# A language-model tower on one core: the attention step of the tensor engine in another order, and the set-up's loads rearranged

## The chip, the core and the metric

The kernel runs on one core of one Trainium2 chip. A core has five engines, each with an instruction queue of its own: PE (TensorE, matrix products and transposes), DVE (VectorE), ACT (ScalarE), POOL (GpSimd) and SP (SyncE, which here only issues DMAs). They meet through semaphores. The metric is the device time of one execution in microseconds (us); less is better. "The profile" is one execution recorded instruction by instruction.

## The reference

Three stages follow each other on 8192 tokens of 256 channels: token features, one attention and mixture-of-experts layer, and one soft mixture of experts. The change touches the first two. Cut to what matters:

```python
# token features, B x S = 4 x 2048
token_embeds, base_pca = emb[input_ids], pca_lookup[input_ids]
pca_feat = window_sum(base_pca * mask, 3) / maximum(window_sum(mask, 3), 1)   # the counts
fused = concat([token_embeds, pca_feat @ proj_w + proj_b]) @ fus_w + fus_b
x = layernorm(fused) * ln_g + ln_b
# causal linear attention over chunks of 64, 16 heads of 16 channels
y = rmsnorm(x, norm1_scale)
q, k = phi(apply_rope(y @ Wq + bq)), phi(apply_rope(y @ Wk + bk))     # phi = elu + 1
v, g = y @ Wv + bv, sigmoid(y @ Wg + bg)
for each chunk:
    S = S + k.T @ v ;  Z = Z + k.sum(0)
    out = g * (q @ S) / (q @ Z + 1e-6)
x = x + out @ Wo + bo
# top-2 of 8 experts, capacity 1280 rows each
probs = softmax(rmsnorm(x, norm2_scale) @ router_W + router_b)
# rank of each token within its expert decides the row it is scattered to
```

## The kernel before, in words

`tower` runs six phases one after the other; each keeps its tensors in on-chip memory and ends with a meeting of all engines. Only `attention_phase` changes. It makes the token features, then handles 64 tiles of 128 tokens in a software pipeline written out by hand: in step i the engines work on tile a = i (embedding product `att_tok`, layer norm), a1 = i-1 (second layer norm `att_xln`, RMS norm, scaled rows `att_xa`), b = i-2 (projections `att_qk` and `att_vg`, rotary, phi), c = i-3 (running state `att_kv`, quotient `att_num`, `att_att`), d = i-4 (output projection `att_wo`, `att_x`), e = i-5 (rows `att_xr` for the router and the scatter). Routing is done per batch of 8 tiles (at the end of 4), a stage per step: logits, choice of the first and second expert, PICKED, RANKED (rank within the expert), PLACED, and then two indirect DMAs per tile by POOL, one tile per step (L613), from step 19 on.

Every engine takes its instructions strictly in the order of `step`. Nothing plans that order at run time; it is the order of the code, and each `wait_ge` in it holds back all that stands behind.

The names used below:

- Every product is kept exact by a split in a high and a low part. So `att_xa` is transposed by PE into the PSUM bank `p_xt` (L394), ACT copies it to `xaT_hi` (L507), DVE subtracts to get `xaT_lo` (L713), and one projection is a bias product (L425) and six products of 512 columns (three for each half of the channels, L132).
- The transposes of `att_xr` for the router (L454) use the bank `p_xt` too; ACT copies them to `xrT` (L543). The router's logits (L416, eight narrow products for two tiles, in every second step) go to `p_tok`; DVE reads them (L806) ahead of the rotary.
- The recurrence from tile to tile: on ACT the first norm `att_n` (L562), on POOL `h` (L625, L626), `rr2` and the residual (L632), then for the tile the second norm's factors (L585 to L587), on ACT `att_xln` (L531), its squares (L534), on POOL the root `rr1` (L580), on ACT `att_xa` (L539). Behind it on ACT stand `xrT` (L543), the two activations of phi (L549, L552), the copies of values and gates (L556, L557), and the next tile's `att_n`.
- The ranks of a batch (L472, L474) are written at the end of a PICKED step to `p_tok`, the bank that `att_tok` and the logits use:

```python
pe.wait_ge(S["picked"], bt + 1)
wait(pe, S["norm1"], min(a + 1, NT))
wait(pe, S["lcopy"], pairs_until(a))
```

- Set-up: SP issues the loads in the order of the code. The reciprocal window counts are made from the mask (`att_inv`, DVE L654 to L658), written to device memory (L302) and read back as rows over all tokens (`length`, "the counts' round trip"); DVE multiplies them in (L675); the feature rows are stored (8 DMAs) and come back as `att_feat` (L331). ACT and DVE wait for all loads that count on `loaded` before they split the weights (L494, L498) and the biases (L682 to L690); POOL makes the weights' low part (L575, L576) before its first norm.

## Time and profile before

| | before |
|---|---|
| median of 3 runs | 2874.78 us (2873.65 to 2882.76) |
| the profiled execution | 2882.05 us |
| its span, first to last instruction | 2880.4 us |
| set-up until the first `att_n` | 58.21 us |
| from there to the `att_n` of the last tile | 707.30 us |
| mean granted PE clock, share of full speed | 0.928 |

The span is what the rows below measure; the execution is 1.65 us longer. The five later phases take the time from about 830 us on and do not change.

### The profile page before, as it was taken

The page shows a single profiled execution, that of the slowest core. Times are in us where ns is not written, and L with a number is a line of the kernel's source. Part 1 is how long each engine was busy: PE and PEld are TensorE (multiplying, and loading weights), DVE is VectorE, ACT ScalarE, POOL GpSimd, SP SyncE. Part 2 cuts the span into 40 slices and gives each one's busy share as a digit, 9 for nine tenths or more (in the row PEclk, how much of TensorE's full clock was granted, in tenths as well). Part 3 has the DMA queues.
Part 4 walks back from the last instruction along what each step waited for, and adds up shares of the span by engine and source line. Part 5 has one row for each costly group of instructions (what it writes and reads, how often), then busy time and mean ns, then how long its engine had stood idle before and what let it go on. Part 6 is the DMA issues. An engine that isn't in the chain of part 4 may idle for free. (4 is left out here: it accounts for less than half of the span.)

```text
span 2880.4 us, 43733 instructions
## 1 busy us (share of the span) xinstructions
PE 2567.3 (89%) x14846; PEld 2034.4 (71%) x14846; DVE 2023.7 (70%) x3575; ACT 1208.2 (42%) x2386; POOL 1507.8 (52%) x1627
## 2 busy tenths in 40 slices
PE   2998888988849999993699999999997599999999
PEld 1666666666649999993466666666664289999999
DVE  4676666666646656653699999999985577777775
ACT  1565555554423333331334334343332155555554
POOL 2556666666632222211567766766753135555556
PEclk9998888888869999997799999999999599999999
DMA  6300000001022232211222322323323744443441
GB/s 164 107 5 18 25 23 20 13 14 41 12 62 79 72 106 72 84 39 57 84 100 103 110 101 103 112 98 103 106 81 104 251 160 133 141 138 132 132 137 55
DMA packets 169600, 251.70 MB, mean 87 GB/s; under 512 B 34149, under 2 KB 83971, under 8 KB 168747
## 3 DMA queue, kind: packets, MB, share of 16 engines
q1 hardware_dynamic: 153578, 213.45, 22.5%
q0 software_dynamic: 15488, 35.49, 4.2%
q8 instruction: 120, 1.97, 0.3%
q14 instruction: 94, 0.76, 0.1%
q10 hardware_dynamic: 320, 0.03, 0.0%
HBM read 142.12 MB, written 115.38 MB: 89 GB/s over the span
## 5 line engine op out<-in xcount | busy, mean ns | idle before, releaser
L1301 PE MATMUL disp_a<-disp_w,disp_xn 128*128 128x512 f32 x1024 | 460.1, 592 | 3.8 <-POOL disp_w L1385 3.8
L1781 POOL TENSOR_TENSOR comb_c_lo<-comb_cc,comb_c_hi 128x512 fp32r<-128x512 f32 x256 | 330.5, 1294 | 252.5 <-ACT comb_c_hi L1758 240.4
L1347 ACT ACTIVATE disp_w<-disp_w 128x1024 f32<-128x1024 f32 x128 | 135.7, 1061 | 491.0 <-DVE disp_w L1453 491.0
L1301 PEld LDWEIGHTS disp_a<-disp_w,disp_xn 128*128 128x128 f32 x1024 | 193.8, 189 | 200.6 <-issue 184.6
L1734 PE MATMUL comb_y<-all_hi,comb_c_hi 128*128 128x256 f32 x1024 | 298.1, 291 | 4.2 <-POOL comb_c_lo L1781 4.2
L1734 PE MATMUL comb_y<-all_hi,comb_c_lo 128*128 128x256 f32 x1024 | 290.4, 284 | 0.0
L1734 PE MATMUL comb_y<-all_lo,comb_c_hi 128*128 128x256 f32 x1024 | 290.2, 283 | 0.0
L1380 POOL TENSOR_TENSOR disp_halves<-disp_w 128x512 f32<-128x512 f32 x128 | 165.4, 1292 | 236.0 <-ACT disp_w L1347 123.2
L1770 ACT ACTIVATE comb_e<-comb_l 128x512 f32<-128x512 f32 x256 | 153.0, 598 | 266.0 <-PE comb_l L1718 265.4
L132 PE MATMUL disp_l<-all_hi,disp_xT_hi 128*128 128x512 f32 x512 | 244.2, 477 | 2.9 <-ACT disp_lb L1349 2.9
L1385 POOL TENSOR_TENSOR disp_w<-disp_w,disp_ru 128x1024 f32<-128x1024 f32 x128 | 244.8, 1913 | 0.0
L1809 DVE TENSOR_TENSOR comb_s<-comb_s,comb_e 128x512 f32<-128x512 f32 x224 | 156.1, 697 | 111.2 <-ACT comb_e L1770 108.4
L1734 PEld LDWEIGHTS comb_y<-all_lo,comb_c_hi 128*128 128x128 f32 x1024 | 196.2, 192 | 12.6 <-issue 3.6
L1448 DVE TENSOR_REDUCE disp_mb<-disp_l 128x32 f32<-128x1024 f32 x128 | 154.5, 1207 | 71.8 <-PE disp_l L132 71.6
L132 PE MATMUL disp_l<-all_lo,disp_xT_hi 128*128 128x512 f32 x512 | 203.1, 397 | 0.0
L132 PE MATMUL disp_l<-all_hi,disp_xT_lo 128*128 128x512 f32 x512 | 203.0, 397 | 0.0
L1734 PEld LDWEIGHTS comb_y<-all_hi,comb_c_hi 128*128 128x128 f32 x1024 | 197.0, 192 | 8.5 <-POOL comb_c_lo L1781 4.7
L1734 PEld LDWEIGHTS comb_y<-all_hi,comb_c_lo 128*128 128x128 f32 x1024 | 196.7, 192 | 0.0
L1055 ACT ACTIVATE moe_hid<-moe_ph,moe_b 128x256 f32<-128x256 f32 x320 | 151.7, 475 | 76.9 <-PE moe_ph L132 74.2
L1824 DVE TENSOR_TENSOR comb_cc<-comb_e,comb_s 128x512 f32<-128x512 f32 x256 | 172.3, 679 | 6.8 <-POOL comb_c_lo L1781 5.7
L1758 ACT CAST comb_c_hi<-comb_cc 128x512 fp32r<-128x512 f32 x256 | 156.8, 613 | 19.2 <-PE comb_y L1734 11.2
L1365 POOL DMA_INDIRECT disp_yb<-scratch_expert_rows,all_rows x128 | 131.8, 1030 | 61.3 <-issue 34.3
(286 smaller groups left out, 7251.5 us busy)
## 6 DMA issues: line engine op xcount, KB each, us to landing
scratch_logits<-disp_lb SPq DMA_DIRECT2D x128, 512.0 KB, 2.7
comb_lt<-scratch_logits SPq DMA_DIRECT2D x64, 1024.0 KB, 5.2
first_raw<-L_attn_W SPq DMA_DIRECT2D x16, 1024.0 KB, 7.4
sexp_ew<-L_ffn_expert_w SPq DMA_DIRECT2D x64, 256.0 KB, 3.7
scratch_dispatched<-att_zero SPq DMA_DIRECT2D x10, 1024.0 KB
moe_xrow<-scratch_dispatched SPq DMA_DIRECT2D x40, 256.0 KB, 4.6
scratch_expert_rows<-moe_y POOLq DMA_DIRECT2D x40, 256.0 KB, 2.9
out<-all_res SPq DMA_DIRECT2D x16, 512.0 KB, 6.8
```

Of the source, the lines that this page charges most:

```text
L132: mm = pe.matmul(out, lhs, rhs, start=first and i == 0, stop=last and i == n - 1)
L1055: act.activation(hid[:, m, :], p_h[m % 4][:, 0:R], ACT.Gelu, bias=b1[:, ep, m:m + 1]).then_inc(S["gelu"], 1)
L1301: mm = pe.matmul(p_a[bank % 3][:], xn[:, g % 2, 2 * m + a, h * (P + 1):h * (P + 1) + P], w[:, k % RING, a * QS:(a + 1) * QS], start=m == 0 ...
L1380: pool.tensor_tensor(halves[:], v[:, :, 0:SOFT_P // 2], v[:, :, SOFT_P // 2:SOFT_P], ALU.add).then_inc(S["halved"], 1)
L1385: pool.tensor_tensor(v, v, ru[:, k % 2].rearrange("p (n a) -> p n a", a=1).broadcast_to([P, PE_N, SOFT_P]), ALU.mult).then_inc(S["d"], 1)
L1448: st.did(dve.tensor_reduce(mb[:], by_expert(l), X, ALU.max))
L1734: mm = pe.matmul(p_y[bank % 3][:, a * D:(a + 1) * D], lhs[:, k % WEIGHTS, cs], rhs[:, j, :], start=j == 0 and a == 0 and n == 0, stop=j == ...
L1758: act.copy(c_hi[:, k % WEIGHTS, :], cc[:, k % WEIGHTS, :]).then_inc(S["chi"], 1)
L1770: act.activation(e[:, k % EXPS, :], p_l[k % 2][:], ACT.Exp).then_inc(S["e"], 1)
L1781: pool.tensor_tensor(c_lo[:, k % WEIGHTS, :], cc[:, k % WEIGHTS, :], c_hi[:, k % WEIGHTS, :].bitcast(F32), ALU.subtract).then_inc(S["clo"], 1)
L1809: ins = dve.tensor_tensor(p_s[c % 3][:], p_s[c % 3][:], e[:, k % EXPS, :], ALU.add)
L1824: dve.tensor_tensor(cc[:, k % WEIGHTS, :], e[:, k % EXPS, :], p_s[c % 3][:], ALU.mult).then_inc(S["c"], 1)
```

## The change

Two parts. In the set-up, SP issues the weights, biases, norm scales and router loads before it waits for the counts; the rotary table is one copy of 16 tiles, laid out so that a partition's rows are contiguous, loaded by one DMA in place of four, and indexed by the tile within its sequence. In the step, `xaT_hi` and `xaT_lo` get two buffers; the transposes of `att_xa` move one step earlier, between the two halves of the `att_vg` projection; their copy and difference move to the end of ACT's and DVE's step; the second half of the state product moves between the halves of the `att_qk` projection; the logits move behind that projection; and the ranks go to the bank `p_tr` of the attention transposes, with other waits.

```diff
-        rope = sb("rope", [P, NT, 3 * HALF])
+        rope = sb("rope", [P, TPB, 3 * HALF])
-        xaT_hi = sb("xaT_hi", [P, DH, P], F32R)
+        xaT_hi = sb("xaT_hi", [P, 2, DH, P], F32R)
...
-            sp.wait_ge(su_dve, COUNTED)
-            sp.wait_ge(lens, N_NEAR)
-            sp.dma_start(len_dram, inv[:]).then_inc(lens, 16)
-            ld(sc1[:], io["norm1"].rearrange("(k p) -> p k", p=P), strided=True)
-            ld(sc2[:], io["norm2"].rearrange("(k p) -> p k", p=P), strided=True)
-            sp.wait_ge(lens, N_NEAR + 16)
...
+            ld(rope[:], io["rope"])
+            sp.wait_ge(su_dve, COUNTED)
+            sp.wait_ge(lens, N_NEAR)
+            sp.dma_start(len_dram, inv[:]).then_inc(lens, 16)
+            sp.wait_ge(lens, N_NEAR + 16)
...
                 if has(d):
                     pe.wait_ge(S["att"], d + 1)
                     wait(pe, S["atT_lo"], d)
+                    wait(pe, S["rread"], ranked_until(i - 2))
...
+                def project(q, bank, done, between=None):
+                    c0 = q * 2 * D
+                    pe.matmul(bank[:], ones_r[:], bias_hl[:, c0:c0 + 2 * D], start=True, stop=False)
+                    bp = b % 2
...
+                    split_product(pe, bank[:], halves[0:1], first=False, last=False)
+                    if between is not None:
+                        between()
+                    split_product(pe, bank[:], halves[1:2], first=False).then_inc(S[done], 1)
+
+                def next_rows():
+
+                    n = a - 1
+                    if has(n):
+                        pe.wait_ge(S["xa"], n + 1)
+                        wait(pe, S["xaT_lo"], n)
+                        wait(pe, S["xrT"], n - 3)
+                        for k in range(DH):
+                            mm = pe.transpose(p_xt[:, k * P:(k + 1) * P], xa[:, n % 2, k * P:(k + 1) * P], ident)
+                        mm.then_inc(S["xaT"], 1)
...
+                    project(0, p_qk, "qk", second_half)
...
                 if pair_at(a) is not None:
-                    wait(pe, S["rread"], ranked_until(a - 1))
...
-                    project(1, p_vg, "vg")
+                    project(1, p_vg, "vg", next_rows)
...
                     pe.wait_ge(S["picked"], bt + 1)
-                    wait(pe, S["norm1"], min(a + 1, NT))
-                    wait(pe, S["lcopy"], pairs_until(a))
+                    wait(pe, S["atT_lo"], min(max(d + 1, 0), NT))
+                    o, end = D, D + (n + 1) * N_EXP
```

On SP, in the set-up, these rows stood from the counts' write (L302) to the rotary table (tensors `first_raw` hold the weights, `att_sc` the norm scales, `all_res` the counts' rows, while it is still free):

```order
L302 DMA scratch_lengths<-att_inv 64x128 [waits att_lens,att_su_dve]
L287 DMA att_sc<-L_attn_norm_scale 128x2x1 x2
L287 DMA all_res<-scratch_lengths 32x2048 [waits att_lens]
L287 DMA all_res<-scratch_lengths 32x2048 x3
L287 DMA att_gain<-L_tok_ln_g 128x256
L287 DMA att_shift<-L_tok_ln_b 128x256
L287 DMA first_raw<-L_attn_Wq 128x2x256
...
L287 DMA scratch_features<-all_res 32x2048 [waits att_feat_made]
L287 DMA scratch_features<-all_res 32x2048 x3
L287 DMA att_raw_r<-L_attn_router_W 128x2x8
L287 DMA att_rb<-L_attn_router_b 128x8
L287 DMA att_rope<-rope 128x16x24 x4
```

and now the same stretch of SP's queue ends so, behind all weights and biases:

```order
L288 DMA first_raw<-L_attn_Wo 128x2x256
...
L288 DMA att_sc<-L_attn_norm_scale 128x2x1 x2
L288 DMA att_raw_r<-L_attn_router_W 128x2x8
L288 DMA att_rb<-L_attn_router_b 128x8
L288 DMA att_rope<-rope 128x384
L316 DMA scratch_lengths<-att_inv 64x128 [waits att_lens,att_su_dve]
L288 DMA all_res<-scratch_lengths 32x2048 [waits att_lens]
L288 DMA all_res<-scratch_lengths 32x2048 x3
L288 DMA scratch_features<-all_res 32x2048 [waits att_feat_made]
L288 DMA scratch_features<-all_res 32x2048 x3
```

The counts' round trip moved behind every load, and nothing stands any more between the feature stores and the first `att_feat`.

On PE, in a step with logits, these rows stood between the state product and the `att_qk` projection:

```order
L380 MATMUL att_kv<-att_v,att_ph 128x136
L394 MATMUL att_xt<-att_cst,att_xa 128x128 [waits att_xrT,att_xaT_lo,att_xa]
L394 MATMUL att_xt<-att_cst,att_xa 128x128
L400 MATMUL att_tr<-att_cst,att_att 128x128 [waits att_atT_lo,att_att]
L400 MATMUL att_tr<-att_cst,att_att 128x128
L406 MATMUL att_num<-att_cst,att_ph 128x128 [waits att_att]
L406 MATMUL att_num<-att_cst,att_ph 128x128
L380 MATMUL att_kv<-att_v,att_ph 128x136 [waits att_bd]
L380 MATMUL att_kv<-att_v,att_ph 128x136
L416 MATMUL att_tok<-att_w_r,att_xrT 128x8 [waits att_norm1,att_lcopy,att_xrT,att_rread]
L416 MATMUL att_tok<-att_w_r,att_xrT 128x8 x3
L425 MATMUL att_qk<-first_hi,att_ones_r 128x512 [waits att_rope_read,att_xaT_hi,att_xaT_lo]
```

and now the projection starts right behind the transposes of `att_att` and `att_ph` (L400 is the latter, as L406 was), with the second state product inside it and the logits (L444) behind:

```order
L400 MATMUL att_num<-att_cst,att_ph 128x128
L408 MATMUL att_qk<-first_hi,att_ones_r 128x512 [waits att_rope_read,att_xaT_hi,att_xaT_lo]
L133 MATMUL att_qk<-first_hi,att_xaT_hi 128x512
L133 MATMUL att_qk<-first_lo,att_xaT_hi 128x512
L133 MATMUL att_qk<-first_hi,att_xaT_lo 128x512
L380 MATMUL att_kv<-att_v,att_ph 128x136 [waits att_bd]
L380 MATMUL att_kv<-att_v,att_ph 128x136
L133 MATMUL att_qk<-first_hi,att_xaT_hi 128x512
L133 MATMUL att_qk<-first_lo,att_xaT_hi 128x512
L133 MATMUL att_qk<-first_hi,att_xaT_lo 128x512
L444 MATMUL att_tok<-att_w_r,att_xrT 128x8 [waits att_lcopy,att_norm1,att_xrT]
L444 MATMUL att_tok<-att_w_r,att_xrT 128x8 x3
```

The second `att_xt` rows stand later in PE's step now, in the middle of `att_vg`:

```order
L133 MATMUL att_vg<-first_hi,att_xaT_lo 128x512
L424 MATMUL att_xt<-att_cst,att_xa 128x128 [waits att_xrT,att_xaT_lo,att_xa]
L424 MATMUL att_xt<-att_cst,att_xa 128x128
L133 MATMUL att_vg<-first_hi,att_xaT_hi 128x512
```

They read the `att_xa` that ACT makes in the same step, where they used to read that of the step before. On ACT the copy of their result (L564, was L507) stands now between phi's exponential and the copy of the values:

```order
L547 ACTIVATE att_xa<-att_xln,att_rr 128x256 [waits att_xaT,att_rr1]
L551 COPY att_xrT<-att_xt 128x256 [waits att_logit,att_xrT_ps]
L557 ACTIVATE att_mn<-att_rp 128x512 [waits att_ex,att_rp]
L560 ACTIVATE att_ex<-att_mn 128x512 [waits att_ph,att_mn]
L564 CAST att_xaT_hi<-att_xt 128x256 [waits att_vg,att_xaT]
L569 COPY att_v<-att_vg 128x2x128 [waits att_att,att_kv,att_vg]
L570 ACTIVATE att_th<-att_vg 128x256
L575 ACTIVATE att_n<-att_tok,att_nb,att_rs 128x256 [waits att_h,att_rstd1]
```

It used to be the first row of ACT's step, behind `att_n`.

## Rows read from the trace of the kernel before

**Rows 1.** The page: its span.

```profile
span 2880.4 us, 43733 instructions
```

**Rows 2.** Busy time in two stretches: PE, PEld, DVE, ACT, POOL, clock, DMA share, GB/s.

```profile
87.02:239.00 151.98, 137.14 (x760) 103.16 (x760) 106.10 (x289) 89.89 (x237) 82.89 (x163) 0.92 0.13 42
239.00:714.67 475.67, 417.16 (x2139) 314.94 (x2140) 314.34 (x906) 248.48 (x663) 314.83 (x533) 0.84 0.07 23
```

**Rows 3.** Set-up in time order: start, length, engine, line, tiles, [idle before, releaser].

```profile
27.66 2.29 DVE L675 TENSOR_TENSOR all_res<-all_res 128x2048 f32<-128x2048 f32 x1
27.83 7.15 SPq L287 DMA_DIRECT2D scratch_features<-all_res  x8
...
37.26 4.67 SPq L287 DMA_DIRECT2D att_rope<-rope  x4
...
45.27 2.19 ACT L494 ACTIVATE first_raw<-first_raw,att_sc 128x1024 f32<-128x1024 f32 x2 [35.82 <-DMA att_rope<-rope]
45.57 1.12 DVE L682 MEMSET first_hi<- 128x1280 f32 x1 [14.84 <-DMA att_rope<-rope]
45.58 1.19 PE L448 MATMUL att_tok<-att_mtab,att_feat 64*128 64x256 f32 x2 [16.04 <-DMA att_feat<-scratch_features]
...
50.48 2.85 DVE L690 CAST first_hi<-all_res 1x1280 fp32r<-1x1280 f32 x1
...
55.49 1.26 POOL L576 TENSOR_TENSOR first_lo<-first_raw,first_hi 128x512 fp32r<-128x512 f32 x1
...
58.21 0.56 ACT L562 ACTIVATE att_n<-att_tok,att_nb,att_rs 128x256 f32<-128x256 f32 x1 [8.35 <-POOL att_nb L587]
```

**Rows 4.** DMA in three stretches of 2 us of the set-up; last columns share, GB/s.

```profile
12.00:14.00 2.00, 0.00 (x0) 0.00 (x0) 0.00 (x0) 0.00 (x0) 0.00 (x0) 1.00 1.09 163
...
16.00:18.00 2.00, 1.23 (x6) 1.14 (x6) 1.85 (x5) 0.00 (x0) 0.00 (x0) 1.00 0.00 0
...
26.00:28.00 2.00, 2.00 (x5) 0.36 (x4) 1.97 (x2) 0.00 (x0) 0.00 (x0) 1.00 1.10 343
```

**Rows 5.** A step without scatter, in time order.

```profile
145.46 0.56 ACT L562 ACTIVATE att_n<-att_tok,att_nb,att_rs 128x256 f32<-128x256 f32 x1 [0.58 <-POOL att_nb L587]
...
146.48 0.37 ACT L507 CAST att_xaT_hi<-att_xt 128x256 fp32r<-128x256 f32 x1
...
151.76 0.39 PE L132 MATMUL att_vg<-first_hi,att_xaT_hi 128*128 128x512 f32 x1
...
152.02 0.51 ACT L539 ACTIVATE att_xa<-att_xln,att_rr 128x256 f32<-128x256 f32 x1 [0.67 <-POOL att_rr L580]
...
153.89 0.35 ACT L556 COPY att_v<-att_vg 128x256 f32<-128x256 f32 x1
...
154.42 0.57 ACT L562 ACTIVATE att_n<-att_tok,att_nb,att_rs 128x256 f32<-128x256 f32 x1
```

**Rows 6.** A step with scatter, in time order.

```profile
393.20 0.51 ACT L539 ACTIVATE att_xa<-att_xln,att_rr 128x256 f32<-128x256 f32 x1 [0.67 <-POOL att_rr L580]
...
394.74 0.97 POOL L613 DMA_INDIRECT scratch_dispatched<-att_xr,att_srow  x1 [0.30 <-issue]
...
397.07 0.56 ACT L562 ACTIVATE att_n<-att_tok,att_nb,att_rs 128x256 f32<-128x256 f32 x1 [1.36 <-POOL att_nb L587]
```

**Rows 7.** A PICKED step and the one after it, in time order.

```profile
397.74 0.22 PE L472 MATMUL att_tok<-att_picked,att_tri_b 128*128 128x72 bf16 x1 [3.14 <-issue]
...
402.96 1.87 PE L416 MATMUL att_tok<-att_w_r,att_xrT 128*128 128x8 f32 x8 [0.86 <-DVE att_carry L851]
...
414.46 0.57 ACT L562 ACTIVATE att_n<-att_tok,att_nb,att_rs 128x256 f32<-128x256 f32 x1
```

**Rows 8.** Three short stretches around two `att_qk` projections; columns as in rows 2.

```profile
154.70:157.80 3.10, 3.04 (x22) 2.61 (x23) 2.25 (x8) 2.23 (x7) 2.65 (x4) 0.99 0.00 0
157.80:161.10 3.30, 3.30 (x9) 2.19 (x8) 0.31 (x2) 1.23 (x4) 1.61 (x5) 0.50 0.00 0
...
404.60:408.00 3.40, 3.40 (x11) 2.27 (x10) 0.17 (x1) 0.51 (x1) 2.49 (x3) 0.50 0.09 30
```

More of the change, by code:

```diff
@@ L388, in step @@
                     kv(c, (u - 3) % 4, 0)
-                if has(b):
-                    pe.wait_ge(S["xa"], b + 1)
-                    wait(pe, S["xaT_lo"], b)
-                    wait(pe, S["xrT"], b - 3)
-                    for k in range(DH):
-                        mm = pe.transpose(p_xt[:, k * P:(k + 1) * P], xa[:, (u - 2) % 2, k * P:(k + 1) * P], ident)
-                    mm.then_inc(S["xaT"], 1)
                 if has(d):
@@ L418, in step @@
                     mm.then_inc(S["logit"], 1)
-                if a == 2:
-                    pe.wait_ge(su_dve, BIASED)
-                    pe.wait_ge(w_low, 2 * DH + DH)
-                def project(q, bank, done):
-                    c0 = q * 2 * D
-                    pe.matmul(bank[:], ones_r[:], bias_hl[:, c0:c0 + 2 * D], start=True, stop=False)
-                    split_product(pe, bank[:], [(xaT_hi[:, k, :], xaT_lo[:, k, :], w_hi[:, k, c0:c0 + 2 * D],
-                                                 w_lo[:, k, c0:c0 + 2 * D]) for k in range(DH)],
-                                  first=False).then_inc(S[done], 1)
-                if has(b):
-                    pe.wait_ge(S["xaT_lo"], b + 1)
-                    pe.wait_ge(S["xaT_hi"], b + 1)
-                    wait(pe, S["rope_read"], b)
-                    project(0, p_qk, "qk")
                 if has(c):
@@ L502, in step @@
                 a, a1, b, c, d, e = i, i - 1, i - 2, i - 3, i - 4, i - 5
-                if has(b):
-                    pp = (u - 2) % 2
-                    act.wait_ge(S["xaT"], b + 1)
-                    wait(act, S["vg"], b)
-                    act.copy(xaT_hi[:].rearrange("p k n -> p (k n)"), p_xt[:, 0:D]).then_inc(S["xaT_hi"], 1)
                 if has(d):
@@ L552, in step @@
                     act.activation(ex[:], mn[:], ACT.Exp, scale=-1.0).then_inc(S["ex"], 1)
+                if has(a1):
+                    act.wait_ge(S["xaT"], a1 + 1)
+                    wait(act, S["vg"], a1 - 1)
+                    act.copy(xaT_hi[:, a1 % 2].rearrange("p k n -> p (k n)"), p_xt[:, 0:D]).then_inc(S["xaT_hi"], 1)
+                if has(b):
                     act.wait_ge(S["vg"], b + 1)
@@ L710, in step @@
                     masked_state(0)
-                if has(b):
-                    dve.wait_ge(S["xaT_hi"], b + 1)
-                    dve.tensor_tensor(xaT_lo[:].rearrange("p k n -> p (k n)"), p_xt[:, 0:D],
-                                      xaT_hi[:].bitcast(F32).rearrange("p k n -> p (k n)"), ALU.subtract).then_inc(S["xaT_lo"], 1)
                 if has(d):
```

63 lines of the change are left out of this document (40 added, 23 removed).

## The prediction

> **What bounds the kernel now.** I read the page first for the span [rows 1], then a table of stretches [rows 2], then the set-up and single steps in order of time. The chain that ended last lies in the last phase and says nothing of the part that changes, so the working goes by stretches. The edges in [rows 2] are starts of ACT's `att_n`: 87.02 is that of tile 3, 239.00 of tile 18, 714.67 of tile 59; tile 0's is at 58.21 [rows 3]. So 15 tiles took 151.98 us, 10.13 each, and 41 tiles took 475.67 us, 11.60 each. The reader is to see that no engine is full in either: PE is busiest with 137.14 and 417.16 us, and that at a mean granted clock of 0.92 and 0.84. At full clock that is 137.14 x 0.92 / 15 = 8.4 and 417.16 x 0.84 / 41 = 8.5 us a tile. DVE has 7.1 and 7.7, POOL 5.5 and 7.7.
>
> What sets a step is a ring over three engines. From `att_n` to the end of `att_xa` it took 152.53 - 145.46 = 7.07 us, and from there to the next `att_n`, over phi and the copies of values and gates on ACT, 154.42 - 152.53 = 1.89 [rows 5]: a floor of 8.96 us. With scatter the two indirect DMAs stand on POOL between `rr1` and the next tile's first norm, and the second part is 397.07 - 393.71 = 3.36 us [rows 6]: a floor of 7.10 + 3.36 = 10.46 us. All time above these floors is a step in which PE was late. Two things made it late. First, the clock: in a step with logits it was granted 0.99 up to 157.80 and 0.50, the lower of its two levels (1.2 against 2.4 GHz), from then to 161.10, the whole `att_qk` product [rows 8]. Ahead of the fall PE had waited and then done only state products, transposes and narrow logits. Second, the PICKED steps: the ranks wait for `att_n` because they share its bank, so PE idled 3.14 us ahead of L472, the next logits waited for the ranks to be read, everything ran at 0.50 [rows 8], and the next `att_n` came 414.46 - 397.07 = 17.39 us later, 6.93 above the floor [rows 6, 7].
>
> The set-up is a chain too: the rotary table's issues end at 41.93 and land at about 45.3; ACT and DVE had both waited for them; POOL finished the low weights at 56.75 and only then made tile 0's norm; `att_n` began at 58.21 [rows 3].
>
> **The change, part by part.**
>
> *Set-up.* The weights' share of this chain goes away: with its issues ahead of the counts, the split (45.27 to 56.75, 11.5 us) can start when the loads have landed, in the twenties, and ends about 10 us before it is needed. What is late next is the feature path and DVE. DVE's chain of counts is unchanged up to L675 at 27.66 and the tables a little later; L675 ends at 29.95, and I put the release at 31. Then come the biases, 45.57 to 53.33 = 7.8 us [rows 3], now at once: done at 38.8. The four stores of the second feature row start at 29.95 as before, but SP goes from them straight to `att_feat`. Before, stores ended at 34.98 on SP's queue, router and rotary issues took until 41.93, and PE had `att_feat` 45.58 - 41.93 = 3.65 us later [rows 3]. Now the issue comes at about 36 (the stores' landing is now waited for in the open) and PE has it at 39.6. Add DVE's statistics and POOL's norm, which took from 56.75 to 58.21, with 1 us for the statistics: `att_n` at about 42.5. Gain 15.7; I take 15. Bounds: 18, if the stores are issued faster with nothing else in the queues; 6, see the rivals. The rotary table's one DMA moves a quarter of the bytes, and its cost is then hidden behind DVE's 27.66; if that cover went, it would be at most the 4.67 us that the four issues took.
>
> *The ring.* Three things move in it. ACT gets the copy to `xaT_hi` between the exponential and the values, where it lies on the way to `att_n`; it used to run behind `att_n`, in slack. It took 0.37 us [rows 5]; back to back such instructions overlap a little, so I take 0.3: the floor without scatter becomes 9.25. With scatter POOL's 3.36 covers 1.89 + 0.3, and the floor stays 10.46. Second, PE now waits for `att_xa` inside `att_vg`. The second half of `att_vg` began at 151.76 in the trace, 0.77 us before `att_xa` ended [rows 5]. From the end of `att_xa`: `xrT` must leave the shared bank (0.37, a copy of the same size as `xaT_hi`), two transposes (0.2, an estimate), half a projection (3.30 / 2 at the lower clock, so 0.8 at the upper [rows 8]): 1.4 us. On ACT the values' copy starts 153.89 - 152.53 = 1.36 us after `att_xa` now [rows 5], and 0.3 later with the new copy ahead of it, 1.66. So this wait is hidden behind phi, by a quarter of a microsecond only. Third, the difference `xaT_lo` (about 0.4 us, by ACT's copy of the same tile) stands between `att_ph` and `att_x` on DVE; `att_x` is wanted by ACT behind `att_n`, which hides it.
>
> *`att_qk` earlier.* PE goes from `att_ph` over one state product and four transposes to `att_qk`, without `att_xa`'s round over ACT and DVE, the second state product and, in every second step, the logits, whose 1.87 us at the lower clock [rows 7] leave this way. The rotary now waits for the logits instead, as DVE reads them first; that is the same 1 us at full clock, behind a product which starts over 1 us sooner. The light work ahead of `att_qk`, where the clock fell in [rows 8], goes from 14 products to 6 in such a step, and the rest of the light work lies between two wide products. I therefore expect the clock to stay at its upper level in most steps, and PE's 8.4 to 9 us to fit under the ring.
>
> *Ranks.* They no longer wait for `att_n`, and the logits no longer for the ranks. The rank products, nine of at most 72 columns, remain at the step's end. A PICKED step should fall from 17.4 to about 11. The new wait on `rread` ahead of `att_tr` is for a read made one step before; nothing is held.
>
> *Sum.* 15 tiles at 9.25 plus 1.5 us for routing on DVE that no longer hides under a shorter step: 140.3, from 151.98. I take a gain of 10. 41 tiles at 10.46 are 428.9, 46.8 us less than now; a quarter stays, because routing's chains on DVE (two stages of choice in one step of the last batches) still push POOL's norm: gain 35. Tiles 0 to 3: 1 us. The scatters of the end and all later phases only move. 15 + 10 + 35 + 1 = 61 us of the profiled execution's 2882.05: 2821. That execution was 7.3 us above the median of 2874.78; in its measure, 2874.78 x 2821 / 2882.05 = 2814 us. A change below 0.3% (8.6 us) can't be told from none here.
>
> **The rivals.**
>
> *1. The gap in the middle of `att_vg` lowers the clock.* With scatter PE reaches the middle up to 10.46 - 8.5 = 2.0 us before `att_xa`, every time, and transposes follow. For it: such idle times ahead of light work went before each fall in [rows 7, 8]. Against it: in the steps at the floor PE idles just as long now, in another place, and the light work is split up. If it holds, steps alternate as now: gain 15 in the scatter stretch, 3 in the one before, 15 in the set-up: 33 us, 2842.
>
> *2. The counts' write is stuck behind the loads.* 1.7 MB (five weights of 0.26, gain and shift 0.26, the rotary table 0.2) now lie in SP's queue ahead of it. DMA was empty from 16 to 18 us; it moved 343 GB/s at best and 163 GB/s early on [rows 4]. At the first rate they need 5 us and the counts' rows land at about 27.5, in time for L675; at 200 GB/s, between the two, they need 8.5 us and L675 starts 4 us late, and with DVE held, 9 us at worst. The gain of the set-up falls to 6: 2823. The Trainium skill states this rule in "DMA: Bandwidth & Descriptors", section "Queues, rings and completion order": on each DMA engine descriptors are consumed in ring order, so a small write issued behind large loads has them ahead of it. By its measured 341 GB/s for 1 MB (section "Bandwidth") the same queue would be an estimated 5 us; the trace's 343 agrees.
>
> *3. All of the excess goes.* The logits and clock were all that kept steps above the floors: 46.8 + 12 + 18 + 2 = 79 us, 2796.
>
> *4. Slower.* The chain `att_xa`, transposes, second half, `att_wo`, `att_x`, POOL, `att_xln`, `att_xa` is a new ring through PE. It has slack only at the upper clock. If every step spent half its PE work at 1.2 GHz, PE would need 8.5 x 1.5 = 12.8 us a tile, 56 x 12.8 = 717 against 627.65 us now: 89 us lost, 15 gained in the set-up, 2948. It decides from 11.2 + 15 / 56 = 11.5 us a tile on. Against it: a step that PE fills is dense, and the dense stretch that followed in [rows 8] brought the clock back within one step.
>
> **How the numbers follow.** Forecast 0.58, rival 1 0.17, rival 2 0.12, rival 3 0.06, rival 4 0.05, and 0.02 for a small loss in the steps that just eats the set-up's gain. Faster 0.93, same 0.02, slower 0.05. The range runs from rival 3 to a little past rival 1, 2796 to 2846; it leaves out rival 4, the cancelling case and tails of 1 and 3.
>
> **What would show it.** Right: `att_n` of tile 0 at 40 to 45 us; 9.1 to 9.4 us a tile before the scatters and 10.4 to 10.9 with them; the granted clock of the second stretch above 0.95; no PE idle time ahead of the rank products; PE waiting for `att_xa` in the middle of `att_vg`. Wrong: L675 held by a DMA; a clock near 0.85 with the wait in mid-product; or DVE, now with more work between `att_ph` and the next state product, in front of PE.

## The result, and the profile after

The changed kernel took 2828.07 us (median of 4, 2825.01 to 2829.31) against 2875.06 us (4 runs, 2873.65 to 2882.76): ratio 0.983, 95% interval 0.981 to 0.9849. 47 us were gained where 61 were forecast. Its profiled execution took 2829.31 us with a span of 2827.6.

The stretches of [rows 2], cut at the same `att_n`, in the table of windows (us, then the busy time of PE, PE's weight loads, DVE, ACT and POOL, the granted clock, DMA share, GB/s). The last line is tiles 59 to 63:

```profile
72.14:214.26 142.12, 130.88 (x760) 93.80 (x760) 107.73 (x291) 89.35 (x238) 82.46 (x163) 1.00 0.13 44
214.26:661.56 447.30, 378.40 (x2148) 274.46 (x2147) 313.48 (x907) 245.33 (x664) 315.85 (x533) 0.97 0.07 25
661.56:711.55 49.99, 43.04 (x221) 31.07 (x221) 33.46 (x106) 24.07 (x65) 35.98 (x58) 0.86 0.04 12
```

The clock rose from 0.92 to 1.00 and from 0.84 to 0.97, and PE's busy time in the scatter stretch fell from 417.16 to 378.40 us with the same products.

The set-up after, in order of time (start, duration, engine, line, operation; in brackets the idle time before and what ended it), beside [rows 3]:

```profile
7.99 2.23 SPq L288 DMA_DIRECT2D att_gain<-L_tok_ln_g  x1
10.26 2.55 SPq L288 DMA_DIRECT2D att_shift<-L_tok_ln_b  x1
12.86 0.44 SPq L288 DMA_DIRECT2D first_raw<-L_attn_Wq  x1
20.92 0.52 SPq L316 DMA_DIRECT2D scratch_lengths<-att_inv  x1
23.32 1.73 SPq L288 DMA_DIRECT2D all_res<-scratch_lengths  x4
26.95 5.11 POOL L588 TENSOR_TENSOR first_lo<-first_raw,first_hi 128x1024 fp32r<-128x1024 f32 x2 [26.37 <-ACT first_hi L511]
30.16 4.05 DVE L688 TENSOR_TENSOR all_res<-all_res 128x2048 f32<-128x2048 f32 x1 [2.59 <-DMA all_res<-scratch_lengths]
32.03 3.30 POOL L589 TENSOR_TENSOR first_lo<-first_raw,first_hi 128x512 fp32r<-128x512 f32 x1
42.85 1.19 PE L467 MATMUL att_tok<-att_mtab,att_feat 64*128 64x256 f32 x2 [14.95 <-DMA att_feat<-scratch_features]
46.27 0.56 ACT L575 ACTIVATE att_n<-att_tok,att_nb,att_rs 128x256 f32<-128x256 f32 x1 [18.52 <-POOL att_nb L600]
```

The weights are out of the chain, as planned: POOL starts on the low part at 26.95, it used to end at 56.75. But DVE waits 2.59 us for the counts' rows, and its multiply (L688, L675 before) takes 4.05 us where it took 2.29, with POOL's L588 beside it. POOL's L589 behind that takes 3.30 where it took 1.26 [rows 3].

A plain step without scatter, in the middle of `att_vg`:

```profile
87.66 0.51 ACT L547 ACTIVATE att_xa<-att_xln,att_rr 128x256 f32<-128x256 f32 x1 [0.66 <-POOL att_rr L593]
88.57 0.41 PE L424 MATMUL att_xt<-att_cst,att_xa 128*128 128x128 f32 x2 [0.76 <-ACT att_xrT L551]
89.52 0.36 ACT L564 CAST att_xaT_hi<-att_xt 128x256 fp32r<-128x256 f32 x1
89.78 0.38 ACT L569 COPY att_v<-att_vg 128x256 f32<-128x256 f32 x1
90.32 0.58 ACT L575 ACTIVATE att_n<-att_tok,att_nb,att_rs 128x256 f32<-128x256 f32 x1
```

The wait in mid-product and the copy on ACT's way are there. From tile 4's `att_n` to tile 5's it took 9.24 us, 9.25 was forecast.

The ranks of the batch that made the 17.39 us of [rows 7], and the next two `att_n`:

```profile
364.49 0.35 PE L487 MATMUL att_tr<-att_picked,att_ones_b 128*128 128x64 bf16 x8
365.64 0.56 ACT L575 ACTIVATE att_n<-att_tok,att_nb,att_rs 128x256 f32<-128x256 f32 x1 [1.08 <-POOL att_nb L600]
368.75 0.21 DVE L863 TENSOR_TENSOR att_rank<-att_tr,att_carry 128x64 f32<-128x64 f32 x1
376.27 0.57 ACT L575 ACTIVATE att_n<-att_tok,att_nb,att_rs 128x256 f32<-128x256 f32 x1 [1.08 <-POOL att_nb L600]
```

PE no longer idles ahead of the ranks; they are done before `att_n`, and the interval is 10.63 us. One interval of the 41 is still long, 15.06 us at tile 52. Its clock, with the transposes that came before the fall:

```profile
575.50:577.00 1.50, 0.38 (x2) 0.00 (x0) 1.04 (x4) 0.61 (x3) 0.78 (x1) 1.00 0.08 22
577.00:578.50 1.50, 0.54 (x4) 0.53 (x5) 0.00 (x0) 1.42 (x4) 1.10 (x2) 1.00 0.02 5
578.50:580.00 1.50, 1.50 (x9) 1.41 (x8) 0.96 (x2) 1.32 (x4) 1.26 (x3) 0.65 0.09 31
580.00:595.00 15.00, 15.00 (x51) 11.09 (x51) 7.53 (x21) 5.83 (x14) 8.61 (x15) 0.50 0.05 16
```

```profile
577.96 0.41 PE L424 MATMUL att_xt<-att_cst,att_xa 128*128 128x128 f32 x2 [2.08 <-ACT att_xrT L551]
```

PE had waited 2.08 us in mid-product, and 1 us behind the end of that wait the clock went to the lower of its two levels, 1.2 GHz, for about 17 us. It is not the only fall among the 41 tiles, only the one that a long interval shows. Four shorter ones, of 3.5 to 4 us, came at tiles 19, 27, 47 and 58; columns as above:

```profile
234.50:237.50 3.00, 3.00 (x12) 2.58 (x11) 1.45 (x3) 1.91 (x6) 2.06 (x5) 0.50 0.27 93
319.50:322.50 3.00, 2.87 (x11) 2.61 (x12) 1.03 (x2) 2.07 (x5) 2.43 (x5) 0.50 0.24 87
534.50:537.50 3.00, 3.00 (x13) 2.62 (x12) 1.24 (x3) 1.99 (x6) 2.24 (x5) 0.51 0.10 34
650.50:653.50 3.00, 3.00 (x11) 2.10 (x10) 1.49 (x5) 1.81 (x6) 2.68 (x5) 0.52 0.02 5
```

And the wait of 2.07 to 2.08 us in mid-product came five times, at tiles 19, 27, 35, 43 and 51: behind two of them the clock fell for about 4 us, behind one for 17, behind two it stayed up.

### The profile page after: what moved, and what is told of

Its sections match the earlier page's. It is cut to its first block and busy times, and to the rows that moved or that the text cites. A ratio compares the mean times of both kernels' runs of the same rounds, so it can differ in the third digit from the quotient of the medians.

```text
span 2827.6 us, 43655 instructions
## 1 busy us (share of the span) xinstructions
PE 2517.2 (89%) x14846; PEld 1979.2 (70%) x14846; DVE 2022.5 (72%) x3575; ACT 1203.5 (43%) x2386; POOL 1505.4 (53%) x1627
## 5 line engine op out<-in xcount | busy, mean ns | idle before, releaser
L1378 POOL DMA_INDIRECT disp_yb<-scratch_expert_rows,all_rows x128 | 131.7, 1029 | 61.5 <-issue 35.1
```

## The experiments

The theory to test: the gain has three sources (the set-up; the ranks; the earlier `att_qk` with the transposes out of the way), and what is missing from the forecast is in the counts' round trip, in POOL beside DVE, and in falls of the clock behind PE's idle time. The rivals stand in each expectation. The table has what all runs gave, from the starts of `att_n` in each trace. "Long" counts intervals over 12 us among the 41 of tiles 18 to 59; "falls" counts how often the granted clock went to its lower level there, read in stretches of 0.5 us, with the time at that level in all. Each ratio is to runs of the kernel before in the same job, whose medians lay between 2875.06 and 2879.89 us.

| kernel | median us | ratio to before (95%) | tile 0 at | 0 to 3 | 3 to 18 | 18 to 59 | long | falls |
|---|---|---|---|---|---|---|---|---|
| before | | | 58.21 | 28.81 | 151.98 | 475.67 | 7 | 20 (156 us) |
| changed | 2828.07 | 0.983 (0.981 to 0.9849) | 46.27 | 25.87 | 142.12 | 447.30 | 1 | 5 (31.5) |
| set-up only | 2869.81 | 0.9969 (0.9955 to 0.9982) | 46.41 | 26.03 | 155.03 | 473.47 | 10 | 18 (148) |
| step only | 2839.79 | 0.9857 (0.9841 to 0.9874) | 58.16 | 25.88 | 142.17 | 451.03 | 2 | 7 (50) |
| ranks only | 2852.04 | 0.9904 (0.9887 to 0.992) | 58.32 | 25.06 | 151.04 | 452.29 | 5 | 17 (116) |
| logits back | 2835.18 | 0.9852 (0.9828 to 0.9876) | 46.45 | 24.74 | 143.08 | 452.15 | 2 | 7 (50) |
| rows behind | 2834.39 | 0.9842 (0.9819 to 0.9865) | 46.32 | 24.74 | 147.16 | 451.79 | 3 | 6 (48.5) |
| copy late | 2858.36 | 0.9916 (0.9886 to 0.9946) | 46.39 | 30.78 | 145.74 | 475.84 | 12 | 13 (133.5) |
| PE filled | 2820.26 | 0.9788 (0.9772 to 0.9805) | 46.50 | 27.09 | 141.91 | 440.55 | 0 | 0 |
| scatters split | 2800.30 | 0.972 (0.9693 to 0.9747) | 46.30 | 25.88 | 143.44 | 425.47 | 1 | 4 (28) |
| split, filled | 2796.94 | 0.9708 (0.9692 to 0.9724) | 46.35 | 28.29 | 141.93 | 415.47 | 0 | 0 |
| loads around trip | 2834.16 | 0.9841 (0.9825 to 0.9858) | 45.25 | 30.28 | 143.56 | 456.53 | 3 | 5 (61.5) |
| split, trip on ACT | 2802.31 | 0.9723 (0.9695 to 0.975) | 47.49 | 30.29 | 143.74 | 417.27 | 0 | 4 (15) |
| split, filled, loads late | 2797.39 | 0.9709 (0.9696 to 0.9723) | 45.84 | 24.74 | 143.30 | 419.66 | 1 | 1 (10.5) |

Behind the `att_n` of tile 63 nearly all of the code is the same in every kernel, and yet that part took between 2108.95 and 2116.87 us. So a few microseconds between two profiled executions say nothing of the change by themselves; the stretches do.

**Set-up only.** The kernel before with the load order and the one rotary table.

> The kernel before with the set-up's part of the change alone (loads ahead of the counts' round trip, one rotary table of 16 tiles). Theory, the two parts add up: att_n of tile 0 at about 46.3 us as in the changed kernel (before 58.21), every later interval as before, so 11.9 us less: 2863 us against 2875. Rival, part of the earlier start is given back because the first steps then run into the zero stores and the feature loads: att_n of tile 3 less than 11 us earlier and a median of 2867 or more.

The start came 11.8 us earlier, and the median 10.0 us lower in the same job, where the theory had 11.9. The rival's mechanism isn't there: `att_n` of tile 3 came at 72.44 us, 14.6 earlier. Between tiles 3 and 18 3.05 us were lost again, at a granted clock of 0.89 against 0.92 in [rows 2], with the same code in the step, and 2.2 won between 18 and 59. So the start is the set-up's; that the rest adds up exactly is not shown, since the falls land elsewhere from one kernel to the next. The interval of the ratio, 13.0 to 5.2 us, holds the 11.9 of the theory and less.

**Step only.** The changed kernel with the set-up's hunks taken back.

> The changed kernel with the set-up of before. Theory: att_n of tile 0 at 58.2 us as before, tiles 0 to 3 in 25.9 us, 3 to 18 in 142.1, 18 to 59 in about 447, so about 41 us less than before: 2834 us. Rival, the step's gain depended on where the set-up left the engines: the stretch of tiles 18 to 59 over 455 us.

As the theory had it: 142.17 and 451.03 us, 40 us less. The two parts' ratios give 3.1 + 14.3 = 17.4 parts in a thousand, the whole change 17.0: within the intervals the parts add up. Tile 52 took 10.86 us here, and tile 44 (14.93) and 58 (14.81) were the long ones: a fall is not tied to one tile.

**Ranks only.** The kernel before with the ranks' waits and bank, of which these are the lines that matter:

```diff
                     wait(pe, S["atT_lo"], d)
+                    wait(pe, S["rread"], ranked_until(i - 2))
...
-                    wait(pe, S["rread"], ranked_until(a - 1))
                     pe.wait_ge(S["xrT"], e)
...
-                    wait(pe, S["norm1"], min(a + 1, NT))
-                    wait(pe, S["lcopy"], pairs_until(a))
-                    o, end = D + 2 * N_EXP, D + 2 * N_EXP + (n + 1) * N_EXP
+                    wait(pe, S["atT_lo"], min(max(d + 1, 0), NT))
+                    o, end = D, D + (n + 1) * N_EXP
```

> The kernel before with the ranks alone moved to the bank of the attention transposes, with their new waits; nothing else of the step moved. Theory, the ranks' wait for att_n and the logits' wait for the ranks made the PICKED steps long: the intervals that took 17.39, 17.39, 14.06, 16.32 and 14.13 us fall to 10.5 to 11.5 and that of tile 16 to about 10, in all 25 to 30 us less: 2847 us. Rival, those steps were long because the clock had fallen in the light work ahead of att_qk, which stays here: they fall to 13 to 14 us only, 10 to 15 us less: 2862 us. The other excess over the floors (the steps with logits at the lower clock) stays under both.

28 us less by the medians of the job. The five intervals went to 10.62, 10.63, 10.98, 10.62 and 10.97, 25.5 us less in all; that of tile 16 went from 14.16 to 11.10, not to 10. That of the batch shown above, in order of time:

```profile
385.67 0.35 PE L472 MATMUL att_tr<-att_picked,att_ones_b 128*128 128x64 bf16 x8
387.41 0.57 ACT L560 ACTIVATE att_n<-att_tok,att_nb,att_rs 128x256 f32<-128x256 f32 x1 [1.71 <-POOL att_nb L585]
398.04 0.56 ACT L560 ACTIVATE att_n<-att_tok,att_nb,att_rs 128x256 f32<-128x256 f32 x1 [1.36 <-POOL att_nb L585]
```

The rival falls: the wait alone made these steps long, with `att_qk` and the logits still in their old order. It is over half of the whole change (9.6 of 17 parts in a thousand). The rest of the step's change shortens what lies ahead of tile 18, from 151.04 to 142.12. Behind it the rest takes the falls from 17 to 5, but only 5 us (452.29 to 447.30) come of that, which fits a floor of 10.46 us on POOL that hides most short falls.

**Logits back.** In the changed kernel, the logits ahead of `att_qk` again.

> The changed kernel with the logits ahead of att_qk again, at their old place. Theory, with the ranks and the att_xa transposes already out of the way, the narrow logits ahead of the wide product bring back some of the falls of the clock, in steps with logits: three to eight intervals over 12 us among tiles 18 to 59, a granted clock there of 0.90 to 0.95 against 0.97, 2835 to 2848 us. Rival, their place doesn't matter once the ranks are gone: 2828 us and a clock of 0.97.

Two long intervals and a clock of 0.95, below the three to eight expected, and the interval of the ratio overlaps that of the changed kernel. The logits' place is worth 5 us of this one trace at most; the time doesn't settle it. The trace shows a part of the mechanism: three of its seven falls, at 259.7, 433.7 and 607.7 us, came within 2 us behind the logits' start, and none of the changed kernel's five did.

**Rows behind.** In the changed kernel:

```diff
-                    project(1, p_vg, "vg", next_rows)
-                else:
-                    next_rows()
+                    project(1, p_vg, "vg")
+                next_rows()
```

> The changed kernel with the transposes of att_xa not between the halves of att_vg but behind the whole product. In the changed kernel one step (15.06 us at tile 52) ran at the lower clock after PE had idled 2.08 us in mid-product in the steps before. Theory, the place of the idle time doesn't matter for the clock, only that PE idles about 2 us in each step and the falls hit the steps behind the long intervals of 11.17: floors of 9.23 and 10.46 as now, one to three intervals over 14 us left, 2826 to 2834 us. Rival, the gap in mid-product is what lowers it: no interval over 14 us and a clock of 0.99 or more from tile 18 to 59, 2824 us or less.

Floors as before, three long intervals and six falls against five: moving the gap out of mid-product doesn't take the falls away. They came behind other waits. The falls at tiles 34 and 50 came behind the wait for DVE's zeroing of the state at the start of a sequence:

```profile
390.36 1.05 PE L380 MATMUL att_kv<-att_v,att_ph 64*128 64x136 f32 x3 [1.60 <-DVE att_kv L887]
```

```profile
388.00:390.00 2.00, 0.75 (x7) 0.55 (x5) 1.36 (x3) 1.39 (x4) 1.69 (x3) 1.00 0.24 86
390.00:392.00 2.00, 1.64 (x6) 1.40 (x7) 0.62 (x2) 0.96 (x3) 1.14 (x4) 0.58 0.00 0
```

**Copy late.** ACT's copy to `xaT_hi` moved behind `att_n`, DVE's `xaT_lo` behind `att_x`.

> The changed kernel with ACT's copy to xaT_hi behind att_n and DVE's difference behind att_x. Theory, that copy (0.37 us, in the way of the values' copy) is what raised the floor without scatters from 8.96 to 9.23: steps of tiles 3 to 18 back at 8.96 to 9.0, 15 x 0.25 = 4 us less there, nothing from tile 18 on, where POOL covers it: 2824 us. Rival, the wait of the second half of att_vg for the transposes sets the 9.23: no change there. If the late difference holds up att_qk, steps get longer than 9.23.

The theory fell twice. The plain steps ahead of tile 18 stayed at 9.24: without the copy the values' copy still starts only when `att_vg` is done, and that waits for the transposes in its middle. And PE now waited ahead of `att_qk`. Such a wait, and the clock behind it:

```profile
303.03 0.50 PE L408 MATMUL att_qk<-first_hi,att_ones_r 128*128 128x512 f32 x1 [1.24 <-DVE att_xaT_lo L804]
```

```profile
303.00:305.00 2.00, 1.97 (x6) 1.23 (x7) 1.26 (x4) 0.97 (x3) 1.92 (x4) 0.65 0.00 0
```

Twelve long intervals, 475.84 us: all of the scatter stretch's gain was gone, with the ranks in their new place. Of the 13 falls, seven came within about 2 us behind the end of such a wait of 0.80 to 1.24 us, a place where the changed kernel has no wait; the other six came behind waits ahead of the state product, for `att_ph` or the zeroing. Not each wait brings one: PE also waited 0.80 us ahead of the `att_qk` at 268.19, and the clock stayed at 1.00 for another 10 us. Two instructions moved at once here, so which of them costs more is not shown. What is shown is that `att_qk` must find its operands ready.

**PE filled.** In the changed kernel, ahead of the wait for `att_xa` in mid-product:

```diff
+                        if i >= 19:
+                            for _ in range(12):
+                                pe.matmul(p_wo[:, D:2 * D], ones_r[:], bias_hl[:, 4 * D:5 * D], start=True, stop=True)
                         pe.wait_ge(S["xa"], n + 1)
```

> The changed kernel with twelve extra products of 256 columns (ones by the output bias, into columns of PE's output bank that nothing reads) ahead of the transposes of att_xa, from step 19 on: 12 x 0.12 = 1.4 us of PE in the place where it idles 1.3 to 2.1 us now. Nothing is left out. Theory, PE's idle time in mid-product is what the falls of the clock follow: no interval over 14 us, granted clock of 0.99 or more between tiles 18 and 59, plain steps still at 10.46, about 443 us for that stretch (447.3 now), 2824 us. Rival, the falls don't depend on it: one to three intervals over 14 us as in the changed kernel and its variants. Rival, the extra products hold up the transposes: plain steps of 10.6 or more, over 2832 us.

```profile
215.50:656.05 440.55, 419.97 (x2643) 327.83 (x2641) 314.50 (x908) 243.82 (x664) 314.02 (x533) 1.00 0.08 25
320.42 0.41 PE L427 MATMUL att_xt<-att_cst,att_xa 128*128 128x128 f32 x2 [0.66 <-ACT att_xrT L554]
```

At tile 27 PE's idle time at this place fell from 2.07 to 0.66 us, and in the plain steps from 1.2 to 1.4 us to nothing. The clock stayed at 1.00 for the whole stretch, no interval was over 12 us, and 495 products more made the kernel faster than the changed one (0.9788 against 0.983, the intervals just apart). The stretch was 6.75 us shorter; another 4.65 us of the two profiled executions' difference lie behind tile 63, where the kernels are nearly the same, so how much of the median's gain the products bring is open. The falls are: none in this stretch, none and one in the two kernels further down that have such products (the one behind another wait), against four to seven in the kernels with the changed step and PE's gap left (13 in the late copy). That the falls in this stretch follow the gap is shown by this. Whether it is the missing idle time or the added work that keeps the clock up can't be told apart here, as the products are both.

**Scatters split.** On POOL, the first of the two indirect DMAs moves ahead of the root `rr1` (`scatter`, not shown, issues those of a tile's two that it is given):

```diff
                     norm(rs2, nb2, mv2, pp, "rstd2")
+                scatter(range(0, 1))
                 if has(a1):
                     pp = (u - 1) % 2
                     pool.wait_ge(S["ssq1"], a1 + 1)
                     rsqrt(rr1[:, pp:pp + 1], ssq1[:, pp:pp + 1]).then_inc(S["rr1"], 1)
-                    for k in range(TOP):
-                        pool.indirect_dma_start(xd_dram, bass.IndirectOffsetOnAxis(ap=srow[:, bt % 3, k, v:v + 1], axis=0),
...
+                scatter(range(1, TOP))
```

> The changed kernel with the first of a tile's two indirect DMAs moved on POOL from behind the root for att_xa to ahead of it, into the 1.26 us in which POOL waits for ACT's squares; the second stays. Theory, the 3.36 us from the end of att_xa to the next att_n, and so the floor of 10.46, are those two DMAs (2.6 us with their issue gaps) in front of the first norm: the 3.36 falls to about 2.2, which ACT's own work needs, the plain steps among tiles 18 to 59 from 10.46 to 9.3 to 9.6, the steps in which DVE routes (10.6 to 11.1 now, about half) by 0 to 0.5 only, so 20 to 30 us less than the changed kernel: about 2803 us. Rival, PE's 8.5 us and its clock or DVE's order stand right behind the floor: plain steps over 10 us, less than 10 us gained. Rival, the moved DMA delays the root for att_xa by more than it frees: plain steps at 10.46 or more.

POOL in a plain step:

```profile
436.03 0.27 POOL L600 TENSOR_SCALAR att_nb<-att_mv,att_rs 128x1 f32<-128x1 f32 x1
436.74 1.08 POOL L618 DMA_INDIRECT scratch_dispatched<-att_xr,att_srow  x1 [0.45 <-issue]
437.86 0.58 POOL L593 TENSOR_TENSOR att_rr<-att_ssq,att_half 128x1 f32<-128x1 f32 x1
438.62 1.04 POOL L618 DMA_INDIRECT scratch_dispatched<-att_xr,att_srow  x1 [0.18 <-issue]
```

The 3.36 us of [rows 6] are 2.35, the way to `att_xa` grew from 7.08 to 7.45, and the plain step is 9.79; 9.3 to 9.6 was expected, as nothing was set aside for that 0.37 us. So the two DMAs were the scatter stretch's floor. 21.8 us were gained there.

**Split and filled.** Both edits, with eight extra products.

> The changed kernel with the split scatters and eight extra products of 256 columns ahead of the transposes of att_xa from step 19 on (0.9 us; PE idles about 1.4 there with the split scatters). Nothing is left out. Theory, the split lowers the floor to 9.79 and the extra products keep the clock up: plain steps 9.79, no interval over 12 us, 414 to 418 us between tiles 18 and 59 against 425.5 with the split alone, 2793 us. Rival, with the shorter step PE has no room for them: plain steps of 10 us or more and no gain over the split alone, 2800 us.

```profile
216.57:632.04 415.47, 400.08 (x2476) 307.44 (x2474) 315.35 (x907) 250.31 (x664) 327.26 (x533) 1.00 0.08 27
```

All as expected in the trace, 3.9 us more than expected in the median. It beats both kernels: 0.9708 against 0.983 for the changed one. Whether the products add anything to the split is not shown: the intervals of the two ratios overlap. Of the trace's 10 us between the two, 6.2 are one fall at tile 52 (15.98 us against 9.81), and a kernel below with the split and without the products took 417.27 us for the stretch.

**Loads around the trip.** The changed kernel with weights and biases, the counts' write, scales and router weights, the counts' rows, and then gain, shift, router bias and rotary table.

> The changed kernel with other loads around the counts' round trip: weights and biases first, then the counts' write, norm scales and router weights in its round trip, then the counts' rows, and gain, shift, router bias and rotary table behind them. Theory, att_n of tile 0 was at 46.3 and not at 42.5 us because the counts' rows were issued 3.7 us later than before and because POOL made the low weights beside DVE's multiply: here the rows are issued by 20.5, the multiply starts at 27.6 and takes 2.3 us instead of 4.05, and att_n(0) comes at 41.5 to 43, so 2824 us. Rival, the transfers behind each other on the DMA engines and not the issues make the rows late: the multiply starts at 29 us or later as it does now, att_n(0) at 45 or later, 2828 us.

```profile
28.52 2.29 DVE L688 TENSOR_TENSOR all_res<-all_res 128x2048 f32<-128x2048 f32 x1 [0.76 <-DMA all_res<-scratch_lengths]
33.41 5.29 POOL L588 TENSOR_TENSOR first_lo<-first_raw,first_hi 128x1024 fp32r<-128x1024 f32 x2 [32.83 <-ACT first_hi L511]
34.13 4.59 DVE L700 TENSOR_SCALAR att_w_r<-att_raw_r,att_sc 128x8 f32<-128x8 f32 x2
39.47 1.19 PE L467 MATMUL att_tok<-att_mtab,att_feat 64*128 64x256 f32 x2 [9.80 <-DMA att_feat<-scratch_features]
43.05 0.43 DVE L774 BATCH_NORM_STATS2 att_st<-att_tok 128x6 f32<-128x256 f32 x1
```

Half right. Alone, the multiply took its 2.29 us, and `att_tok` came 3.4 us earlier (39.47). But POOL now ran beside DVE's bias instructions: two tiny ones (L700) took 4.59 us in place of 0.35 in the changed kernel, and DVE reached the statistics at 43.05. `att_n` gained 1.0 us, and the kernel was not faster for it: 0.9841, the interval overlapping that of the changed kernel. The first two weights' issues took 2.2 and 2.6 us, as gain's and shift's had: whatever SP issues first behind the token and mask rows waits.

**Split, trip on ACT.** With the split scatters: the counts' write and rows on ACT's DMA queue, `pool.wait_ge(feat_made, 2)` ahead of the low weights, and the last three bias instructions behind tile 0's statistics.

> The changed kernel with the split scatters and another set-up: the counts' write and the counts' rows go through ACT's DMA queue in place of SP's, POOL makes the low weights only when DVE's multiply of the counts is done, and the last three bias instructions of DVE (3.1 us) stand behind the statistics of tile 0. Theory, what kept att_n of tile 0 at 46.3 and not 42.5 us was the counts' round trip behind the loads on SP (2.6 us) and POOL beside DVE (1.8 us): the multiply starts at 27.6 and takes 2.3 us, att_tok comes at 38.5 and att_n(0) at 41.5 to 43, so 4 us less than with the split scatters alone: 2796 us against 2800. Rival, the rows come late on ACT's queue too, because the DMA engines are busy with the loads: the multiply starts at 29 or later and att_n(0) is at 44 or later. Rival, POOL's low weights now run beside the bias instructions and stretch them past 40 us, so att_n(0) waits for DVE as in the run with the loads around the round trip.

```profile
17.70 0.48 ACTq L501 DMA_DIRECT2D scratch_lengths<-att_inv  x1
22.27 4.55 ACTq L504 DMA_DIRECT2D all_res<-scratch_lengths  x4
31.46 2.29 DVE L694 TENSOR_TENSOR all_res<-all_res 128x2048 f32<-128x2048 f32 x1 [3.89 <-DMA all_res<-scratch_lengths]
44.65 1.48 DVE L786 TENSOR_TENSOR all_res<-all_res,first_hi 1x1280 f32<-1x1280 f32 x1
44.78 2.24 POOL L594 TENSOR_TENSOR att_rs<-att_ve,att_half 128x1 f32<-128x1 f32 x1
```

The theory fell: on a queue of its own the write took 4.6 us until the rows could be issued (1.8 in the kernel before, whose DMA engines were empty then [rows 4]), and the moved bias instructions stretched POOL's root from 0.57 to 2.24 us. `att_n` of tile 0 came at 47.49, later than in the changed kernel, and the median is that of the split alone within the intervals. The Trainium skill, "DMA: Bandwidth & Descriptors", section "Queues, rings and completion order", says that SP's and ACT's queues are rings on the same 16 engines, and that a completion increment lands only behind all earlier writes of its engine, across its queues. The 4.6 us on ACT's queue beside SP's loads agree with that; the trace doesn't tell the write's own wait from that of its increment.

**Split, filled, loads late.** As "split and filled", with the counts' round trip first, as before, and all loads ahead of the feature stores.

> The same as the run with both (split scatters, eight extra products), but the set-up's loads start behind the counts' round trip as in the kernel before, and the router's and the one rotary load stand ahead of the feature stores. Theory, the counts' write is slow when the loads are in transfer (4.6 us on ACT's own queue, 1.8 us in the kernel before with the DMA engines empty), so here the counts' rows are issued at 19.6 as before, DVE's multiply starts at 27.6, takes 2.3 us, all loads have landed by 32, and POOL has made the low weights by about 42: att_n of tile 0 at 43 to 44.5 against 46.3, 2791 us. Rival, the later weights put POOL's low part beside DVE's biases and at the end of the chain: att_n(0) at 46 or later, and nothing gained over the other order.

The multiply started at 27.79 and took 2.29 us, but POOL's low weights (36.70 to 44.39) were now the end of the chain: 45.84. The median is that of the other order. Between tiles 18 and 59 one fall came in spite of the eight products, at tile 58 (14.25 us), behind a wait that they don't fill:

```profile
619.17 0.73 PE L380 MATMUL att_kv<-att_v,att_ph 64*128 64x136 f32 x4 [2.11 <-DVE att_ph L803]
```

Three orders of the loads on SP's queue end within 1.1 us of each other (45.25 to 46.35): what one takes from the counts, another takes from POOL or DVE.

## Why the prediction was right, and where its sizes were off

The forecast held as a whole, and so did its three main parts. These steps of the working missed: two prices in the set-up, half of the reason for the floor of 9.25, PE's own need, the reason for the time above the floor of 10.46, and the extent of rival 1.

**What bounds it, and the sum.** Forecast and trace, from the starts of `att_n`: set-up 15 and 11.9; tiles 0 to 3 1 and 2.9; 3 to 18 10 and 9.9; 18 to 59 35 and 28.4; 59 to 63 nothing and 0.9; the rest nothing and 1.2 lost. 61 and 52.8 us. The measured medians are 47 apart, since the profiled execution of before was 7.0 above its median and that of after 1.2.

**Set-up, 15: measured 11.9.** `att_n` of tile 0 came at 46.27, outside the 40 to 45 that was named as right, and L675 (L688 now) held by a DMA was named as a sign of being wrong: it was held for 2.59 us. The order of events was right; two prices were not. I let L675 start at 27.66 as before; it started at 30.16, since the counts' write was issued at 20.92 (behind the loads, two of which took 2.2 and 2.6 us to issue) and not at 17.75. That is rival 2's mechanism in part: 2.5 us where it had 4, and 9 at worst. And I took the multiply at its old 2.29 us; it took 4.05 beside POOL's low weights, a neighbour that it didn't have before. The Trainium skill, "SBUF — State Buffer", section "SBUF: two separate sides", calls the port pair that DVE and GpSimd share an exclusive lock, held for a whole instruction, which DVE's instructions with two SBUF inputs want. The traces agree: 2.29 us alone, 4.05 beside POOL, with its end at 34.21, 2.15 us behind the end of POOL's L588 (32.06), as if it had only then begun; and POOL's L589, 1.26 us before, ended at 35.33, 1.12 us behind the multiply.

**Floors, 9.25 and 10.46: measured 9.24 and 10.43 to 10.46.** The size was right. The reason was only half of it: I had the copy to `xaT_hi` as the cause and the wait in mid-product a quarter of a microsecond behind it. With the copy moved away the step stayed at 9.24, so both set it.

**`att_qk` earlier, and the clock.** 0.97, above the 0.95 that was named, and 5 falls in the stretch in place of 20. With the ranks alone it was still 17, so the new order of PE's step took most of them away. The late copy shows that it hangs on `att_qk`'s operands. PE's need was set too low: I scaled its whole busy time by the clock and got 8.4 and 8.5 us a tile, but at a clock of 1.00 it was busy for 130.88 / 15 = 8.7 us. That left it 1.2 to 1.4 us ahead of `att_xa` in plain steps, not 2.0.

**Ranks.** From 17.4 to about 11 was forecast, 10.63 came, and that step alone gave 28 us.

**Scatter stretch: a quarter of 46.8 us stays (12): measured 18.4** (447.30 - 41 x 10.46). With PE filled it was 440.55, an excess of 11.7. That this is the 12 us of the forecast is luck as to its reason. I had DVE's routing chains holding up POOL's norm, but in the filled kernel POOL waited for DVE's statistics in one of the 41 steps, that of tile 57 (0.99 us). Of the 11.7 us, 7.0 lie in POOL's instructions on one column, each of which takes 0.23 to 0.57 us elsewhere and longer when DVE works beside it. The same instruction at tiles 20 and 21, the second beside DVE's `att_ph` (257.45 to 258.13):

```profile
247.04 0.23 POOL L601 TENSOR_SCALAR att_ve<-att_mv 128x1 f32<-128x1 f32 x1
257.53 0.69 POOL L601 TENSOR_SCALAR att_ve<-att_mv 128x1 f32<-128x1 f32 x1
```

Routing has a part in it, as its eight instructions ahead of the rotary move DVE's later ones to that place; no run takes it out. Of the 6.7 us on top in the changed kernel, 4.6 at tile 52 are rival 1's, and 0.6 at tile 58 are the clock behind a wait for `att_ph`. Another 1.9 are three intervals of 11.17 us that the filled kernel has at about 10.5; in each of the changed kernel's five such intervals POOL's tiny L600 took 0.77 us instead of 0.27, beside DVE's rotary. I had given rival 1 all or nothing; four of the five falls stand at or behind that gap, and only one costs much. Moving the gap out of the middle of `att_vg` leaves it as it is.

**Rivals 3 and 4** didn't come: 18.4 us of the excess stayed, and PE had its slack.

## What to carry to other kernels

When an engine's floor is read from a trace, look at once at what else stands inside it: one DMA issue on POOL could go into its idle time and was worth 1.1% (0.972 against 0.983), nearly two thirds of what the whole change had brought. A wait that PE takes for a bank it could do without can cost twice, once as idle time and once as the clock behind it; where the wait can't go, a few products without use can be cheaper than the gap. Four of the changed kernel's five falls cost 0.6 us or less each, as the floor hid them: count falls of the clock, and not only long steps. A chain that a new order takes off the critical path runs beside other work: price its neighbours too.

## What the runs showed of the hardware that I had not expected

- Twelve extra products a tile (1.4 us of PE) made the kernel faster, with the granted clock at 1.00 for 440.55 us where it had been 0.97, and no fall where there had been five.
- A wait of 2.07 to 2.08 us that came back five times brought the clock down in three of them: for 4 us twice, for 17 once.
- A small DMA write was done at most 1.8 us after its issue with the DMA engines empty, 2.4 us behind loads on the same queue, and 4.6 us on the other queue with loads in transfer.
- DVE and POOL stretch each other even with tiny instructions: 0.35 us became 4.59 on DVE, 0.57 became 2.24 on POOL. In the filled kernel 7.0 of 11.7 us above the floor were of this kind, in instructions of a quarter to half a microsecond.
